# First batch's edge tiles used where they are made, and their shift moved to VectorE

### What does this kernel compute?

```python
x_proj = jnp.einsum('bnd,hdf->bhnf', x, W)
e = jax.nn.leaky_relu(e_src[..., :, None] + e_dst[..., None, :], ALPHA)
beta = jax.nn.softplus(beta_tilde)
e = e + (beta * jnp.log(prior + EPS))[:, None, :, :]      # prior is adj
e = jnp.where(adj[None, None, :, :] > 0, e, neg_inf)
attn = jax.nn.softmax(e, axis=-1)
h = jnp.einsum('bhij,bhjf->bhif', attn, x_proj)
...
x = _layernorm(x + _L0_gnn_ref(x, adj, adj[None], ...))
x = _layernorm(x + _L1_gnn_ref(x, adj, ...))
x = _layernorm(x + _L2_gnn_ref(x, adj, ...))
x = _layernorm(x + _L3_gnn_ref(x, adj, ...))
```

### Which lines change?

In the first batch the edge tiles are multiplied from the buffers in which they are made: two quarters of `hilo`, two of `ks[2]`, two of `qs[3]`, one of `qs[2]`, and `U2`, none of which is used yet. They are stored to `edge_d` later, for the batches behind, and the first batch loads none. The first users of these buffers wait for the first batch's last multiply and for the stores. The shift moves from GpSimd to VectorE.

```diff
-    "pool": dict(clip=1.15, ad=1.35, res=2.35, eps=1.1),
+    "pool": dict(clip=1.15, ad=1.35, res=2.35),
...
     def tile_freed_by(self, stage):
-        return self.tiles[i - G_TILES][1] if i >= G_TILES else ("eds", i)
+        return self.tiles[i - G_TILES][1] if i >= G_TILES else None
...
+                    step(at.tile(g, jt, q) + 1.5, stage, ("rho", b, 4 * g + q), ("wg", b, g),
+                         ("edge", b, g, jt) if b else ("edm", jt),
...
-        step(t + 5.0, ("eds", it), ("edm", it))
+        step(20.0 + 9.0 * it, ("eds", it), ("edm", it))
...
+        first_edges = [quarter(hilo..., 0), quarter(hilo..., 1), quarter(ks[2], 0), quarter(ks[2], 1),
+                       quarter(qs[3], 0), quarter(qs[3], 1), quarter(qs[2], 1), U2[:, :]]
...
-                    sp.dma_start(edge_d[t, :, :], ring[:, t, :]).then_inc(s_adjT[t], 16)
+                    sp.dma_start(edge_d[t, :, :], first_edges[t]).then_inc(s_adjT[t], 16)
...
-                if name == "eps":
-                    raw = ring[:, t, :].bitcast(I32)
-                    pool.wait_ge(s_abs8, t + 1)
-                    nc.gpsimd.tensor_scalar(ring[:, t, :], raw, 0.0, EPS_LOG, ALU.max, ALU.add).then_inc(s_eps, 1)
+                elif name == "eps":
+                    dve.wait_ge(s_abs8, t + 1)
+                    nc.vector.tensor_scalar(first_edges[t], first_edges[t].bitcast(I32), 0.0, EPS_LOG, ALU.max, ALU.add)\
+                        .then_inc(s_eps, 1)
...
                 elif name == "mul":
+                    if b:
+                        e = edge_no[b, g, jt]
+                        edge = edges[:, e % EDGES, :]
+                        if q == 0:
+                            dve.wait_ge(s_edge[e % EDGES], 16 * (e // EDGES + 1))
+                    else:
+                        edge = first_edges[jt]
+                        if q == 0:
+                            dve.wait_ge(s_ed, jt + 1)
...
-                    if user[0] == "eds":
-                        dve.wait_ge(s_adjT[user[1]], 32)
-                    else:
+                    if user:
                         dve.wait_ge(s_gmm, sums_use[user])
```

More of the change, by code:

```diff
@@ L58 @@
     "dve": dict(mul=1.25, hn=1.0, xadd=1.12, xadd1=1.26, stat=2.25, gam=4.34, norm=2.15, top=1.4, tau=1.28, dm=0.4,
-                vp=0.7, top1=1.3, dm1=0.25, vm1=0.65, l1=1.35, lo=1.2, vb=1.13, mxr=1.17, mrl=0.2, mto=0.1, mu=0.62, absn=0.6, abs8=0.65, edm=1.2, lw=3.0),
-    "pool": dict(clip=1.15, ad=1.35, res=2.35, eps=1.1),
+                vp=0.7, top1=1.3, dm1=0.25, vm1=0.65, l1=1.35, lo=1.2, vb=1.13, mxr=1.17, mrl=0.2, mto=0.1, mu=0.62, absn=0.6, abs8=0.65, eps=0.67, edm=1.2, lw=3.0),
+    "pool": dict(clip=1.15, ad=1.35, res=2.35),
     "sp": dict(gx=0.5, rowd=0.5, rho=0.5, edge=0.5, adjn=0.5, absd=0.5, abl=0.5, ld=0.5, st=0.5, stack=1.0, mrd=0.5,
@@ L110, in __init__ @@
                 rows += [(at.tile(g, 0, q), (("rho", b, 4 * g + q), ("mul", b, g, NT - 1, q))) for q in range(4)]
-                edges += [(at.tile(g, jt, 0), (b, g, jt)) for jt in range(NT)]
+                edges += [(at.tile(g, jt, 0), (b, g, jt)) for jt in range(NT) if b]
                 u0.append((at.tile(g, NT - 1, 3) + 3.0, (("gev", b, g), ("ut", b, g))))
@@ L237, in project @@
             use(t1, (m, layer, b), ("lo", layer, b, i), x)
-            step(t1 + 1.0, ("hi", layer, b, i), (m, layer, b), when(older, "stack", *(older or ()), i))
+            step(t1 + 1.0, ("hi", layer, b, i), (m, layer, b), when(older, "stack", *(older or ()), i), when(not older, "mul", 0, 1, NT - 1, 3),
+                 when(not older, "eds", NT - 1))
             step(t1 + 2.0, ("lo", layer, b, i), ("hi", layer, b, i))
@@ L296, in stages @@
                 t = at.tile(g, jt, 0)
-                older = seq.edge_before((b, g, jt))
-                step(t - 8.0, ("edge", b, g, jt), when(older, "mul", *(older or ()), 3), when(not b, "eds", jt))
+                older = seq.edge_before((b, g, jt)) if b else None
+                if b:
+                    step(t - 8.0, ("edge", b, g, jt), when(older, "mul", *(older or ()), 3), ("eds", jt))
                 for q in range(4):
@@ L301, in stages @@
                     older = (jt, q - 1) if q else (jt - 1, 3)
-                    step(at.tile(g, jt, q) + 1.5, stage, ("rho", b, 4 * g + q), ("wg", b, g), ("edge", b, g, jt),
+                    step(at.tile(g, jt, q) + 1.5, stage, ("rho", b, 4 * g + q), ("wg", b, g),
+                         ("edge", b, g, jt) if b else ("edm", jt),
                          seq.tile_freed_by(stage), when(older > (0, -1), "mul", b, g, *older))
@@ L617, in build, with quarter @@
         vals1 = U3[:, :].rearrange("p (t d) -> p t d", d=P + 1)
+        def quarter(t, i):
+            return t[:, 2 * i:2 * i + 2, :].rearrange("p a n -> p (a n)").bitcast(F32)
+        first_edges = [quarter(hilo[:, :, :, :].rearrange("p a b n -> p (a b) n"), 0), quarter(hilo[:, :, :, :].rearrange("p a b n -> p (a b) n"), 1),
+                       quarter(ks[2], 0), quarter(ks[2], 1), quarter(qs[3], 0), quarter(qs[3], 1), quarter(qs[2], 1), U2[:, :]]
         s_xw = sem("psum_filled")
@@ L725, in l3d @@
             return ap.rearrange("p (t d) -> p t d", d=P)
+        FIRST_IN = {(2, 0): (6,), (2, 1): (2, 3), (3, 0): (4, 5), (3, 1): ()}
         FIRST_LOADS = [
@@ L791, in _ @@
                     b, g, jt = key
-                    if b == 0:
-                        sp.wait_ge(s_adjT[jt], 32)
+                    sp.wait_ge(s_adjT[jt], 32)
                     i = edge_no[key] % EDGES
@@ L852, in _ @@
                             sp.wait_ge(*filled(("sc", l, b - 1, 2 * NT - 1, h)))
+                    else:
+                        sp.wait_ge(s_mul, nth["mul", 0, 1, NT - 1, 3])
+                        for t in FIRST_IN[l, m]:
+                            sp.wait_ge(s_adjT[t], 32)
                     sp.wait_ge(s_part[m], 16 * parts[l, b])
@@ L884, in _ @@
                 name, key = stage[0], stage[1:]
-                if name == "eps":
-                    t, = key
-                    raw = ring[:, t, :].bitcast(I32)
-                    pool.wait_ge(s_abs8, t + 1)
-                    nc.gpsimd.tensor_scalar(ring[:, t, :], raw, 0.0, EPS_LOG, ALU.max, ALU.add).then_inc(s_eps, 1)
-                elif name == "clip":
+                if name == "clip":
                     b, i, p = key
@@ L929, in _ @@
                         act.wait_ge(s_gx, 16)
-                    act.dma_start(ring[:, t, :].bitcast(I32), adjT[t * P:(t + 1) * P, :]).then_inc(s_adjT[t], 16)
+                    act.dma_start(first_edges[t].bitcast(I32), adjT[t * P:(t + 1) * P, :]).then_inc(s_adjT[t], 16)
                 elif name == "pow":
@@ L936, in _ @@
                     act.wait_ge(s_eps, t + 1)
-                    nc.scalar.activation(pair[:, 2 + t % 2, :], ring[:, t, :], ACT.Ln).then_inc(s_ln, 1)
+                    nc.scalar.activation(pair[:, 2 + t % 2, :], first_edges[t], ACT.Ln).then_inc(s_ln, 1)
                     act.wait_ge(s_ln, t + 1)
@@ L1017, in _ @@
                         act.wait_ge(s_part[m], 16 * parts[seq.parts_before(l, b)])
+                    else:
+                        act.wait_ge(s_mul, nth["mul", 0, 1, NT - 1, 3])
+                        act.wait_ge(s_adjT[m], 32)
                     nc.scalar.activation(hilo[:, m, 0, :], slot((src, l, b)), ACT.Identity, bias=bcol[l, src][:, :])\
@@ L1115, in _ @@
                     dve.wait_ge(s_adjT[t], 16)
-                    nc.vector.tensor_scalar(absent[:, t, :], ring[:, t, :].bitcast(I32), 0.0, -1.0, ALU.is_equal, ALU.mult,
+                    nc.vector.tensor_scalar(absent[:, t, :], first_edges[t].bitcast(I32), 0.0, -1.0, ALU.is_equal, ALU.mult,
                                             saturate=False).then_inc(s_abs8, 1)
+                elif name == "eps":
+                    t, = key
+                    dve.wait_ge(s_abs8, t + 1)
+                    nc.vector.tensor_scalar(first_edges[t], first_edges[t].bitcast(I32), 0.0, EPS_LOG, ALU.max, ALU.add)\
+                        .then_inc(s_eps, 1)
                 elif name == "edm":
@@ L1120, in _ @@
                     dve.wait_ge(s_pw, t + 1)
-                    nc.vector.scalar_tensor_tensor(ring[:, t, :], ring[:, t, :], EPS_LOG, pair[:, 2 + t % 2, :],
+                    nc.vector.scalar_tensor_tensor(first_edges[t], first_edges[t], EPS_LOG, pair[:, 2 + t % 2, :],
                                                    ALU.is_gt, ALU.mult).then_inc(s_ed, 1)
@@ L1127, in _ @@
                     h = 4 * g + q
-                    e = edge_no[b, g, jt]
-                    if q == 0:
-                        dve.wait_ge(s_edge[e % EDGES], 16 * (e // EDGES + 1))
+                    if b:
+                        e = edge_no[b, g, jt]
+                        edge = edges[:, e % EDGES, :]
+                        if q == 0:
+                            dve.wait_ge(s_edge[e % EDGES], 16 * (e // EDGES + 1))
+                    else:
```

(13 more changed lines are left out.)

### What did one profiled run look like?

How to read it: one execution, slowest core, us unless ns; L and a number is a source line. 1 busy time by engine, 2 the same in 40 slices (tenths; PEclk the granted TensorE clock), 3 DMA queues, 4 the chain that set the end, 5 groups by cost and what they waited for, 6 DMA issues and landing times.

```text
span 2055.0 us, 30464 instructions
## 1 busy us (share of the span) xinstructions
PE 1733.1 (84%) x10360; PEld 672.3 (33%) x10360; DVE 1622.5 (79%) x2811; ACT 1173.9 (57%) x2115; POOL 588.0 (29%) x413
## 2 busy tenths in 40 slices
PE   3467669877889999898989889898989898988877
PEld 1124224323433334333423333332423343322312
DVE  5998798988999789887999789878988676264361
ACT  4101224435665676457665766557655776698585
POOL 6000175422350144204340244104340343154000
PEclk9778789988999999999999999999999999999959
DMA  7562532443144422542244413552153303210210
GB/s 277 181 225 83 165 113 73 143 134 119 47 134 134 151 60 83 159 150 82 67 149 134 119 54 101 144 165 57 58 154 93 98 16 93 73 47 17 72 41 11
DMA packets 144952, 219.81 MB, mean 107 GB/s; under 512 B 10080, under 2 KB 86368, under 8 KB 144800
## 3 DMA queue, kind: packets, MB, share of 16 engines
q1 hardware_dynamic: 143648, 213.68, 34.2%
q10 hardware_dynamic: 1152, 4.19, 0.5%
HBM read 177.61 MB, written 40.11 MB: 106 GB/s over the span
## 4 chain that ended last, share of the span: by engine, by line
PE 47%; DVE 23%; issue 10%; ACT 8%; DMA 8%; POOL 3%; SPq 1%; DVEq 0%; ACTq 0%; POOLq 0%
DVE ring L1140 10%; PE psX L1502 8%; PE psX L1528 8%; PE psX L1409 7%; PE psX L1503 7%; ACT psX L1030 4%; PE psX L1510 4%; PE psX L1464 3%; DVE psX L1330 3%; DMA parts_d<-hilo 3%; ACT pair L1054 2%; PE psX L1486 2%; DMA ks<-parts_d 2%; POOL pair L895 2%; DVE ring L1305 2%
## 5 line engine op out<-in xcount | busy, mean ns | idle before, releaser
L1140 DVE SCALAR_TENSOR_TENSOR ring<-rho,cj,edges 128x1024 f32<-128x1024 f32 x512 | 679.8, 1375 | 46.6 <-DMA edges<-edge_d 20.2
L1054 ACT ACTIVATE pair<-psX 128x512 f32<-128x512 f32 x1024 | 548.4, 600 | 291.0 <-PE psX L1503 290.4
L895 POOL TENSOR_SCALAR pair<-pair 128x1024 f32<-128x1024 f32 x256 | 329.7, 1293 | 699.0 <-ACT pair L1054 698.7
L1502 PE MATMUL psX<-qs,ks 96*128 96x512 f16 (+1 forms) x1024 | 399.6, 390 | 61.1 <-DVE chunk L1358 17.2
L1503 PE MATMUL psX<-absent,identb 128*128 128x512 fp8e4 x1024 | 396.9, 388 | 0.0
L1409 PE MATMUL psX<-ring,vp 128*32 128x512 f32 x2048 | 287.4, 683 | 92.3 <-DVE ring L1140 85.2
L1330 DVE CUSTOM_DVE_ANT_0 psX<-psX,absrow 128x1024 f32<-128x1024 f32 x256 | 309.4, 1235 | 47.5 <-PE psX L1486 47.4
L1030 ACT ACTIVATE psX<-psX,mcol 128x1024 f32<-128x1024 f32 x256 | 279.2, 1091 | 98.2 <-DVE mcol L1330 97.3
L1528 PE MATMUL psX<-pair,vals 128*32 128x512 f32 x2048 | 274.4, 606 | 4.0 <-ACT den_log L1065 1.8
L1502 PEld LDWEIGHTS psX<-qs,ks 96*128 96x128 f16 (+1 forms) x1024 | 100.6, 98 | 432.0 <-issue 204.6
L905 POOL TENSOR_TENSOR U<-U,chunk 128x512 f32<-128x512 f32 x112 | 164.0, 1465 | 214.2 <-DVE chunk L1358 209.5
(11 more groups left out here) (127 smaller groups left out, 1531.3 us busy)
## 6 DMA issues: line engine op xcount, KB each, us to landing
edges<-edge_d SPq DMA_DIRECT2D x128, 512.0 KB, 3.4
rho<-rows_d SPq DMA_DIRECT2D x64, 512.0 KB, 5.1
absrow<-absent_d SPq DMA_DIRECT2D x64, 256.0 KB, 2.6
xb<-xs_d SPq DMA_DIRECT2D x32, 512.0 KB, 4.1
parts_d<-hilo SPq DMA_DIRECT2D x32, 512.0 KB, 5.1
xs_d<-xb SPq DMA_DIRECT2D x24, 512.0 KB, 3.2
qs<-parts_d SPq DMA_DIRECT2D x48, 256.0 KB, 3.9
ks<-parts_d SPq DMA_DIRECT2D x48, 256.0 KB, 4.1
```

Of the source, the lines that this page charges most:

```text
L895: nc.gpsimd.tensor_scalar(tile, tile, math.exp(CLIP), math.exp(-CLIP), ALU.min, ALU.max).then_inc(s_clip, 1)
L1054: nc.scalar.activation(pair[:, 2 * (m % 2) + h // 2, (h % 2) * HALF:(h % 2 + 1) * HALF], slot(use), ACT.Exp)\
L1140: nc.vector.scalar_tensor_tensor(g_buf(stage), rho_buf(("rho", b, h)), cj[:, b % 2, jt, h:h + 1], edges[:, e % EDGES, :], ALU.max, ALU.mul ...
L1502: mm(o, ks[l][0:n_rows, h, jt * P:(jt + 1) * P], qs[l][0:n_rows, h, cols], start=True, stop=False)
```

### How fast was the old version?

| | us |
|---|---|
| median of 3 runs | 2049.32 (2047.45 to 2052.03) |
| the profiled execution's own time | 2056.79 |
| its span in the profile | 2055.0 |
| TensorE busy | 1733.1 (84%) |
| VectorE busy | 1622.5 (79%) |
| ScalarE busy | 1173.9 (57%) |
| GpSimd busy | 588.0 (29%) |

### What was predicted before the run?

The making of edge tiles, on GpSimd's shift, was taken to pace the start, then VectorE. VectorE's 11.7 us idle less 5.5 for shifts less 2 for holes gave about 4.2 us: 2049.3 to about 2045 us, range 2037 to 2053.

### What happened to the run time?

Change in run time: -0.62%.

The changed kernel takes 2038.80 us (median of 19 runs, 2032.41 to 2048.16), the kernel before 2051.61 us beside it: ratio 0.9938, 95% interval 0.9927 to 0.9950. That is 12.8 us less, between 10.3 and 15.0. The time lies in the predicted range, 1.8 us above its lower end, but the gain is three times the 4.2 us of the forecast: the 16 us of the range held it, not the sum.

A forecast was written before the change was run, and what follows sets the result against it.

The forecast's parts named there:

- VectorE's free time between 20 and 60 us, 11.7 us, less the added shift is what can be won: First batch, 20 to 60 us: VectorE idles 11.7 us, and the moved shift adds 8 x 0.69 = 5.5 us to it.
- At most about 6.2 us can be won: VectorE, 20 to 60 us: all its other work stays, so 11.7 us idle less 5.5 us of shifts caps the gain.
- Some 2 us of holes will be left: VectorE, 20 to 60 us: ScalarE's two passes a tile and the rows' landing still leave about 2 us idle.
- The making of the tiles on GpSimd paces the kernel: Until 53.78 us: waits sit on GpSimd's shift of tile after tile, 4.51 us for the last, before VectorE's multiplies limit.
- A new order of instructions could move the time by some 3 us either way: Whole kernel: reordered instructions could make it faster or slower by as much as the rows' case, about 3 us.
- The gain arrives at the end nearly whole: Behind the first batch: later batches follow in fixed order, so about 4.2 us reach the end, giving about 2045.1 us.
- The broadcast rows, not the shift, might hold the multiplies: First batch: rows' loads keep some 9 of 11.7 us of holes; about 3 us slower, 2052 us; no separate chance given.

### Why was the prediction right in direction and range, and wrong in size?

The main cause, as measured: VectorE limits the start, and the change closes its holes while the edge tiles are made, 11.7 us between 20 and 60 us before and 0.7 us after. The first batch's residual add, which ends its first layer, came at 155.5 us before and at 145.6 us after (the whole kernel: 2051.6 and 2038.8 us). One part of the change alone can bring next to nothing there:

- With the shift on VectorE and the store and load kept, the add came at 154.2 us (2047.9 us, against 2052.3 before): the tiles were made early, and the multiplies waited 7.6 us for loads and stores.
- With the multiplies in place, the shift on GpSimd and the order of before, it came at 156.5 us (2054.6 against 2056.2): the multiplies stood behind tiles made one every 3.6 to 4.5 us.
- With the same, but an order that puts ten multiplies between the tiles, it came at 147.7 us (2045.0 against 2052.3).

Of the orders tried, only the whole change and the last of these closed the holes.

The steps of the prediction:

- VectorE's free time between 20 and 60 us, 11.7 us, less the added shift is what can be won: right as a method. The shift costs the 8 x 0.69 = 5.5 us that were estimated from the compare of the same tile.
- At most about 6.2 us can be won: wrong, and this is the step that failed. It took the length of VectorE's other operations as fixed. Before, some that ran beside GpSimd's shift were stretched: eight compares took 8 x 1.00 = 8.0 us instead of 8 x 0.69 = 5.5, and two tiny operations on 128 partitions took 1.0 and 0.9 us instead of 0.2. That is 2.5 + 0.9 + 0.7 = 4.1 us which the change gave back. That GpSimd's shift is the cause was shown by adding eight idle shifts on GpSimd to the changed kernel: the multiplies then ran without a gap 8.9 us later, the residual add came 11.7 us later, and with 2050.4 us against 2052.3 before nearly the whole gain was gone. The Trainium skill says in "SBUF — State Buffer", section "SBUF: two separate sides", that GpSimd and some VectorE operations share a pair of SBUF ports under an exclusive lock, which whoever starts first holds for its whole instruction. The traces agree that the two engines hinder each other, but no VectorE operation got longer by more than 0.86 us, where GpSimd's shift takes 3.6 us or more.
- Some 2 us of holes will be left: 0.7 us were. With the terms as measured, 11.7 - 0.7 - 5.5 + 4.1 = 9.6 us, against the 9.9 us seen at the residual add. The forecast had 4.2 us: 4.1 of the difference is the stretching, 1.3 the holes.
- The making of the tiles on GpSimd paces the kernel: true of the old order only. With the multiplies in place and a planner that knew the 3.67 us, GpSimd ended its last shift at 49.0 us, about as late as before (50.3 us), and 7.8 of the 9.9 us at the residual add were won. Moving the shift as well brought the other 2.1 us: left on GpSimd, it stretched twelve operations of VectorE by 9.2 us together, while on VectorE it takes 5.5 us itself. The chain of waits names what VectorE waited for in its order, not what it could have done meanwhile.
- A new order of instructions could move the time by some 3 us either way: too little. With the multiplies in place and the shift on GpSimd, the order alone moved the residual add by 8.8 us (147.7 against 156.5 us).
- The gain arrives at the end nearly whole: at least that. In the two traces the lead is 9.7 us at 695 us. The medians differ by 12.8 us, with 10.3 as the lower end of the interval. Behind the first batch the order of instructions is the same, and single executions of one kernel differ by more than 10 us, so the last 3 us were not traced to a cause and stay open. The trace before cannot settle it: its execution took 2056.8 us, 5.2 above the median. Between its residual adds at 712 and 942 us all six other traces win 2.9 to 4.9 us on it, also that of the kernel in which only the order of the first 130 us differs.
- The broadcast rows, not the shift, might hold the multiplies (the way to a slower kernel): did not happen. The first four loads of the rows were issued from 22.9 us on, and the first multiply, at 36.6 us, did not wait for one.

### What carries over to other kernels?

Where an engine limits a stretch, count what its holes could hold, and also compare each operation's duration there with the same operation elsewhere: stretching is lost time that a sum of busy time does not show. When a fixed order and a slow hand-over both keep an engine idle, removing one alone can bring nothing, so test the parts alone and together. A wrong duration in a planner can cost the gain: with the multiplies in place and the shift on GpSimd, 1.1 us for the shift in place of 3.67 us lost the 7.8 us at the residual add again. It is no cure by itself: in the kernel before, the same correction brought nothing (156.2 against 155.5 us).

### What did the runs show of the hardware that was not expected?

GpSimd's shift from int32 to f32 on 128x1024 took 3.6 to 4.5 us, but once 10.4 us (the last shift in the kernel before with another order; why is not shown). Its f32 minimum and maximum on the same size took 1.25 us on average in the changed kernel. VectorE did the shift in 0.69 us. Of VectorE's operations beside GpSimd's shift most kept their length, and the others got longer, most often by 0.83 to 0.86 us and never by more; among them were operations of 0.17 us.
